# A new order of all jobs in an attention, RWKV and ternary FFN layer on eight cores

## The diff under test

Every job keeps its operations and buffers. JOB_TABLE is replaced: the same 861 jobs stand in another order, and most products go to another bank. In make_order a third number is kept with each product, the count of filled uses of its bank, which equals the second number here, as no values job has a bank. In the diff, "..." stands for table lines left out.

```diff
--- before.py
+++ after.py
@@ -86,69 +86,69 @@
 
 NTERMS = 3
 JOB_TABLE = """
-turn:pro0@0 ln:pro0 ln_apply:pro0 kv:0@1 turned:pro0 qT_copy:0 kv_mean:0 qT:0@2 raw:0@3 raw:1@4 kvT:0@5 flag_rows kv_scale:0 rotate:0 swap:0 rotate:1
-raw:2@6 ln:pro1 low:0 content:0:1@0 restack:0:0@1 swap:1 kvT_copy:0 restack:0:1@2 high:0 raw:3@3 content_high:0:1 content_low:0:1 stacked:0:0
-ln_apply:pro1 content:0:0@4 low:1 high:1 stacked:0:1 turn:pro1@5 swap:2 restack:0:2@1 rotate:2 content_low:0:0 content_high:0:0 rotate:3 turned:pro1
...
-piece:94@2 values:20 project_add:0 step:46@4 piece:95@5 step:47@1 join:9 acc:7 values:21 values:22 values:23 out:6@6 normalise:6 piece:96@4
-maximum:9@0 out:7@1 step:48@2 step:49@3 heads_copy:1 step:50@5 normalise:7 split:9 piece:97@6 heads:1@4 piece:98@1 piece:99@2 piece:100@0 step:51@3
-step:52@6 piece:101@4 piece:102@5 step:53@1 step:54@3 step:55@2 piece:103@6 piece:104@0 piece:105@1 ternary_load values:24 values:25 piece:106@4
-piece:107@5 piece:108@6 fill:15 piece:109@3 values:26 project:1@0 project_add:1 step:56@2 step:57@1 piece:110@4 piece:111@5 step:58@6 step:59@2
-join:10 ln:ffn1_0 step:60@3 step:61@0 piece:112@1 piece:113@6 piece:114@2 abs split:10 values:27 ln_apply:ffn1_0 scales acc:8 maximum:10@4 values:28
-values:29 step:62@5 step:63@3 mix_weights step:64@0 step:65@1 step:66@6 step:67@5 step:68@2 piece:115@3 piece:116@0 values:30 abs_sum@1 piece:117@4
-values:31 values:32 normalise:8 values:33 out:8@6 piece:118@5 step:69@1 piece:119@2 step:70@3 piece:120@0 step:71@4 acc:9 values:34 values:35
-piece:121@6 piece:122@1 piece:123@3 piece:124@5 piece:125@4 step:72@2 step:73@0 step:74@6 step:75@1 turn:ffn1_0@2 piece:126@3 piece:127@0 step:76@5
-step:77@6 join:11 turned:ffn1_0 values:36 values:37 piece:128@4 piece:129@1 piece:130@3 piece:131@5 piece:132@0 values:38 step:78@6 step:79@2
-gelu:0:1:0 piece:133@4 maximum:11@1 piece:134@3 piece:135@6 piece:136@5 gelu:0:1:1 hidden:0:1:0@2 hidden:0:1:1@0 hidden:0:1:2@4 split:11 piece:137@3
-piece:138@6 piece:139@2 piece:140@5 piece:141@0 gelu:0:1:2 gelu:0:1:3 hidden:0:1:3@1 step:80@4 step:81@3 step:82@6 out:9@1 ffn_add:0:1 ffn_out:0:1@2
...
-step:156@2 out:14@1 step:157@4 step:158@0 step:159@5 scan:1 values:75 acc:15 values:76 values:77 values:78 values:79 gelu_table ratio:1 out:15@6
-heads:3@1 project:3@3 heads_copy:3 turn:ffn2_1@2 turn:ffn1_2@4 turned:ffn2_1 hidden:2:1:0@0 turned:ffn1_2 hidden:2:1:1@5 hidden:2:1:2@6 gelu:2:1:0
-hidden:2:1:3@1 rwkv_add:1 ln:ffn2_1 normalise:14 normalise:15 ln_apply:ffn2_1 project_add:3 ln:ffn1_2 ln_apply:ffn1_2 gelu:2:1:1 gelu:2:1:2 gelu:2:1:3
-ffn_add:2:1 ffn_out:2:1@3 ln:rwkv_2 ln_apply:rwkv_2 clamp:2 turn:rwkv_2@2 rk:2@4 store:1 store:2 rv:2@0 turned:rwkv_2 exp_k:2 tanh:2 rr:2@5
-hidden:1:2:0@6 hidden:1:2:1@1 rwkv_out:2@3 hidden:1:2:2@2 hidden:1:2:3@4 gelu_table:2 gelu:1:2:0 gelu:1:2:1 gelu:1:2:2 gelu:1:2:3 turned:ffn2_2
-ffn_out:1:2@0 gelu:2:2:0 kv_mul:2 turn:ffn2_2@5 scan:2 hidden:2:2:0@6 hidden:2:2:1@1 hidden:2:2:2@3 ratio:2 rwkv_add:2 ln:ffn2_2 ln_apply:ffn2_2
-ffn_add:1:2 ffn_add:2:2 gelu:2:2:1 hidden:2:2:3@2 gelu:2:2:2 gelu:2:2:3 ffn_out:2:2@4
+ln:pro0 flag_rows turned:pro0 turn:pro0@0 qT:0@1 ln_apply:pro0 kv:0@2 raw:0@3 qT_copy:0 kv_mean:0 raw:1@4 raw:2@5 kv_scale:0 swap:0 swap:1
+content_fill rotate:0 rotate:1 kvT:0@6 kvT_copy:0 high:0 raw:3@0 content:0:1@1 ln:pro1 high:1 swap:2 stacked:0:0 stacked:0:1 restack:0:0@2
+content_high:0:1 content_high:0:0 low:0 stacked:0:2 turned:pro1 restack:0:1@3 restack:0:2@4 content:0:0@6 restack:0:3@2 turn:pro1@3 swap:3
...
+acc:6 values:17 out:5@0 piece:91@1 piece:92@5 piece:93@3 piece:94@4 piece:95@6 values:18 values:19 join:9 project:0@2 project_add:0 step:41@1
+piece:96@5 piece:97@3 piece:98@4 normalise:5 ternary_load fill:15 step:42@6 step:43@2 step:44@1 step:45@5 split:9 step:46@3 step:47@6 piece:99@4
+low:15 maximum:9@2 values:20 out:6@0 piece:100@1 piece:101@5 step:48@2 step:49@3 values:21 values:22 values:23 normalise:6 step:50@4 step:51@6
+step:52@2 step:53@1 piece:102@3 acc:7 step:54@5 step:55@0 step:56@4 step:57@6 piece:103@2 piece:104@3 piece:105@1 values:24 piece:106@2 values:25
+values:26 values:27 values:28 abs piece:107@3 scales step:58@1 step:59@5 piece:108@2 abs_sum@0 normalise:7 out:7@4 step:60@6 step:61@3 step:62@1
+piece:109@5 piece:110@0 piece:111@2 acc:8 values:29 join:10 step:63@6 step:64@4 step:65@3 values:30 heads_copy:1 values:31 piece:112@5 piece:113@1
+piece:114@0 maximum:10@2 heads:1@6 step:66@4 step:67@3 step:68@5 split:10 piece:115@1 piece:116@0 piece:117@2 piece:118@6 mix_weights piece:119@4
+step:69@3 piece:120@1 piece:121@5 values:32 values:33 piece:122@0 step:70@2 step:71@3 piece:123@6 project_add:1 values:34 values:35 step:72@4
+project:1@1 piece:124@5 piece:125@2 ln:ffn1_0 step:73@0 step:74@3 step:75@6 acc:9 piece:126@1 piece:127@4 join:11 ln_apply:ffn1_0 out:8@5 normalise:8
+step:76@0 split:11 step:77@2 step:78@3 values:36 values:37 values:38 step:79@6 piece:128@1 step:80@0 step:81@4 values:39 step:82@2 maximum:11@3
+step:83@5 piece:129@6 piece:130@0 turn:ffn1_0@4 values:40 turned:ffn1_0 values:41 piece:131@2 piece:132@5 piece:133@3 gelu:0:1:0 hidden:0:1:0@1
+hidden:0:1:1@4 piece:134@6 hidden:0:1:2@0 piece:135@2 piece:136@5 piece:137@3 piece:138@1 out:9@6 gelu:0:1:1 gelu:0:1:2 step:84@4 step:85@0
+normalise:9 hidden:0:1:3@2 step:86@5 piece:139@3 piece:140@1 piece:141@6 step:87@4 step:88@0 acc:10 piece:142@5 piece:143@3 step:89@4 join:12
...
+step:157@5 step:158@2 step:159@6 acc:15 values:76 ln_apply:ffn1_2 values:77 values:78 ffn_add:2:1 values:79 heads_copy:3 ln:rwkv_2 ln_apply:rwkv_2
+out:15@3 heads:3@4 turned:ffn2_1 turned:ffn1_2 turn:ffn2_1@0 project:3@1 gelu:2:1:0 turn:ffn1_2@5 clamp:2 hidden:2:1:0@2 hidden:2:1:1@6 kv_mul:2
+gelu:2:1:1 gelu:2:1:2 gelu:2:1:3 gelu:1:2:0 gelu:1:2:1 gelu:1:2:2 hidden:2:1:2@3 turned:rwkv_2 hidden:2:1:3@4 ffn_out:2:1@0 scan:2 hidden:1:2:0@1
+hidden:1:2:1@5 hidden:1:2:2@2 gelu_table hidden:1:2:3@6 turn:rwkv_2@3 store:1 ratio:2 rk:2@4 rr:2@0 rwkv_add:2 store:2 exp_k:2 ln:ffn2_2 tanh:2
+gelu:1:2:3 rv:2@1 rwkv_out:2@5 ffn_out:1:2@2 turn:ffn2_2@3 turned:ffn2_2 gelu:2:2:0 gelu:2:2:1 ln_apply:ffn2_2 hidden:2:2:0@4 hidden:2:2:1@1
+hidden:2:2:2@0 ffn_add:1:2 ffn_add:2:2 hidden:2:2:3@6 gelu:2:2:2 ffn_out:2:2@5 gelu_table:2 gelu:2:2:3
 """
 
 
@@ -157,7 +157,8 @@
 
 
 
-    order, where, had = [], {}, [0] * NBANK
+
+    order, where, had, given = [], {}, [0] * NBANK, [0] * NBANK
     for text in JOB_TABLE.split():
         text, _, bank = text.partition("@")
         kind, *at = text.split(":")
@@ -165,7 +166,8 @@
         order.append(job)
         if bank:
             had[int(bank)] += 1
-            where[job] = (int(bank), had[int(bank)])
+            given[int(bank)] += kind != "values"
+            where[job] = (int(bank), had[int(bank)], given[int(bank)])
     return order, where
 
 
@@ -321,12 +323,12 @@
         stored = sem("stored")
 
         def full(eng, *use):
-            b, n = WHERE[use]
+            b, _, n = WHERE[use]
             eng.wait_ge(full_[b], n)
             return shared[b]
 
         def read(eng, *use):
-            b, n = WHERE[use]
+            b, n, _ = WHERE[use]
             eng.wait_ge(read_[b], n)
 
         def freed(ins, *use):
```

More of the change, by code:

```diff
@@ L88 @@
 JOB_TABLE = """
-turn:pro0@0 ln:pro0 ln_apply:pro0 kv:0@1 turned:pro0 qT_copy:0 kv_mean:0 qT:0@2 raw:0@3 raw:1@4 kvT:0@5 flag_rows kv_scale:0 rotate:0 swap:0 rotate:1
-raw:2@6 ln:pro1 low:0 content:0:1@0 restack:0:0@1 swap:1 kvT_copy:0 restack:0:1@2 high:0 raw:3@3 content_high:0:1 content_low:0:1 stacked:0:0
-ln_apply:pro1 content:0:0@4 low:1 high:1 stacked:0:1 turn:pro1@5 swap:2 restack:0:2@1 rotate:2 content_low:0:0 content_high:0:0 rotate:3 turned:pro1
-restack:0:3@0 restack:1:0@2 raw:8@6 low:2 restack:1:1@5 stacked:0:2 stacked:0:3 swap:3 v:0@4 high:2 rotate:8 stacked:1:0 swap:8 stacked:1:1
@@ L93 @@
[L93 to L116, removed]
@@ L125 @@
-step:77@6 join:11 turned:ffn1_0 values:36 values:37 piece:128@4 piece:129@1 piece:130@3 piece:131@5 piece:132@0 values:38 step:78@6 step:79@2
-gelu:0:1:0 piece:133@4 maximum:11@1 piece:134@3 piece:135@6 piece:136@5 gelu:0:1:1 hidden:0:1:0@2 hidden:0:1:1@0 hidden:0:1:2@4 split:11 piece:137@3
-piece:138@6 piece:139@2 piece:140@5 piece:141@0 gelu:0:1:2 gelu:0:1:3 hidden:0:1:3@1 step:80@4 step:81@3 step:82@6 out:9@1 ffn_add:0:1 ffn_out:0:1@2
-step:83@5 step:84@0 piece:142@4 piece:143@3 step:85@6 values:39 join:12 acc:10 values:40 values:41 normalise:9 piece:144@5 ln:rwkv_0 step:86@2
@@ L129 @@
[L129 to L132, removed]
@@ L133 @@
-step:103@5 step:104@6 piece:160@1 piece:161@3 step:105@2 maximum:13@0 heads:2@5 piece:162@6 values:50 heads_copy:2 project:2@1 step:106@2 step:107@3
-split:13 project_add:2 step:108@5 step:109@6 step:110@0 step:111@1 ln:ffn1_1 piece:163@2 values:51 values:52 values:53 ln_apply:ffn1_1 piece:164@3
-piece:165@2 step:112@5 step:113@6 piece:166@0 piece:167@1 piece:168@3 step:114@5 values:54 step:115@2 kv_mul:0 values:55 step:116@6 acc:12
```

(57 more changed lines are left out.)

## The program it belongs to

```python
x = x + attn_a(_layernorm(x))     # 16 heads of 8 + 32 rope, causal softmax, T = 1024, C = 128
x = x + ffn(_layernorm(x))
x = x + attn_b(_layernorm(x))     # RWKV: k, v, r = mix(x) @ W; two scans over time; sigmoid(r) * wkv / wk
x = x + ffn(_layernorm(x))        # the same weights again

def _ternary(w):
    scale = jnp.maximum(jnp.mean(jnp.abs(w)), 1e-08)
    w_t = jnp.clip(jnp.round(w / scale), -1.0, 1.0)
    return w + jax.lax.stop_gradient(w_t - w)

def _L0_ffn_ref(x, W1, b1, W2, b2):
    h = jnp.einsum('bsd,fd->bsf', x, _ternary(W1)) + b1
    h = jax.nn.gelu(h, approximate=False)
    return jnp.einsum('bsf,df->bsd', h, _ternary(W2)) + b2
```

## Where the time went without the edit

| | before |
|---|---|
| time, median of 3 | 297.08 us (296.37 to 297.1) |
| profiled execution: its own time, span of the slowest core | 296.84 us, 294.8 us |
| spans of the eight cores | 286.8 to 294.8 us |
| TensorE matmul busy | 256.2 us (87%) |
| VectorE, ScalarE, GpSimd busy | 194.8, 161.0, 106.2 us |
| TensorE busy in 100:120, 120:140, 140:160 us | 19.41, 19.81, 19.93 us |
| TensorE busy in 160:180, 180:200, 200:220, 220:240 us | 17.34, 20.00, 20.00, 19.77 us |
| last products of attention (acc) | 249.35 to 250.33 us |

### One profiled run, no edit

How to read it: one execution, slowest core, us unless ns; L and a number is a source line. 1 busy time by engine, 2 the same in 40 slices (tenths; PEclk the granted TensorE clock), 3 DMA queues, 4 the chain that set the end, 5 groups by cost and what they waited for, 6 DMA issues and landing times. The chain is left out here.

```text
span 294.8 us, 5045 instructions; the slowest of 8 cores (286.8 to 294.8 us)
## 1 busy us (share of the span) xinstructions
PE 256.2 (87%) x1652; PEld 163.0 (55%) x1652; DVE 194.8 (66%) x589; ACT 161.0 (55%) x323; POOL 106.2 (36%) x124
## 2 busy tenths in 40 slices
PE   0798998769799799999999699999999999495696
PEld 0423644335455456667766277766667765273574
DVE  2245699799878878888888337867896771302730
ACT  2154989665436346656656355546877576322412
POOL 3196589994232860642169600000000030000300
PEclk9996999988999799999999699999999999657759
DMA  7440358389570284789100000000000000000001
GB/s 217 128 66 10 62 82 118 62 128 130 70 108 18 85 117 48 111 111 126 53 3 0 1 0 3 1 3 1 2 0 3 1 4 0 2 0 0 0 0 38
DMA packets 6633, 14.11 MB, mean 48 GB/s; under 512 B 1706, under 2 KB 2602, under 8 KB 6602
## 3 DMA queue, kind: packets, MB, share of 16 engines
q0 software_dynamic: 3344, 8.43, 20.6%
q1 hardware_dynamic: 2688, 4.40, 6.8%
q10 hardware_dynamic: 576, 0.97, 1.1%
HBM read 3.95 MB, written 0.26 MB: 14 GB/s over the span
## 5 line engine op out<-in xcount | busy, mean ns | idle before, releaser
L736 ACT ACTIVATE probs<-shared 128x512 f32<-128x512 f32 (+1 forms) x160 | 79.9, 561 | 51.4 <-PE shared L513 19.8
L912 DVE CUSTOM_DVE_ANT_0 shared<-shared,future_strip 128x128 f32<-128x128 f32 (+3 forms) x128 | 61.1, 502 | 16.6 <-PE shared L488 16.1
L508 PE MATMUL shared<-q,k 123*128 123x256 f32 x320 | 60.3, 307 | 3.5 <-DMA q<-m_parts 2.7
L488 PE MATMUL shared<-k,q 121*128 121x512 f32 (+2 forms) x192 | 61.6, 400 | 1.5 <-ACT qkvT L680 0.8
L508 PEld LDWEIGHTS shared<-q,k 123*128 123x128 f32 x320 | 47.4, 191 | 14.9 <-issue 6.8
L915 DVE TENSOR_REDUCE mx<-shared 128x1 f32<-128x512 f32 x64 | 44.0, 687 | 9.3 <-PE shared L488 8.7
L1072 POOL TENSOR_TENSOR rstd<-var_eps,half_neg 128x2 f32<-128x2 f32 (+1 forms) x10 | 8.8, 881 | 97.3 <-DVE var_eps L842 97.3
L533 PE MATMUL acc<-probs,v_all 128*32 128x256 f32 (+1 forms) x640 | 42.5, 370 | 0.7 <-ACT probs L736 0.7
L488 PEld LDWEIGHTS shared<-k,q 121*128 121x128 f32 x192 | 33.0, 194 | 17.6 <-issue 11.0
L533 PEld LDWEIGHTS acc<-probs,v_all 128*32 128x32 f32 x640 | 15.7, 110 | 18.4 <-issue 10.2
L467 PE MATMUL shared<-rope,pick 128*96 128x512 f32 x64 | 21.2, 462 | 4.4 <-DVE rope L894 1.7
(11 more groups left out here) (141 smaller groups left out, 369.4 us busy)
## 6 DMA issues: line engine op xcount, KB each, us to landing
q<-rope POOLq DMA_DIRECT2D x12, 256.0 KB, 5.6
k<-rope POOLq DMA_DIRECT2D x6, 256.0 KB, 7.5
k<-probs POOLq DMA_DIRECT2D x6, 256.0 KB, 6.2
table<-rope_table SPq DMA_DIRECT2D x2, 512.0 KB, 6.1
q<-cont SPq DMA_DIRECT2D x12, 64.0 KB
k<-cont SPq DMA_DIRECT2D x12, 64.0 KB
q<-cont POOLq DMA_DIRECT2D x12, 64.0 KB, 7.3
k<-cont POOLq DMA_DIRECT2D x12, 64.0 KB, 7.2
```

Of the source, the lines that this page charges most:

```text
L488: give(nc.tensor.matmul(ps[:, 0:wide], q_stack[i // HB][0:FLAG_ROW + 1, HG * g + h, i % HB * P:(i % HB + 1) * P], k_stack[kh][0:FLAG_ROW + ...
L508: ins = nc.tensor.matmul(ps[:, hh * Q:(hh + 1) * Q], k_stack[j // HB][0:NROW, h, j % HB * P:(j % HB + 1) * P], q_stack[c * Q // H][0:NROW, ...
L736: freed(nc.scalar.activation(dst, src, ACT.Exp, scale=SCALE), "step", n)
L912: ins = nc.vector.tensor_tensor_reduce(ps, ps, future_strip[:, H - width:H], 1.0, NEVER, ALU.add, ALU.max, accum_out=dst)
```

## Measured

Faster: a run takes 1.2% less time than it did.

The new order takes 0.9877 of the old one's time (95% interval 0.9835 to 0.9919), 1.2% less: 293.7 us for the old kernel's 297.38. The ratio rests on the three of the new kernel's 20 executions in which no core fell behind, 292.46 to 294.45 us. Over all 20 of each the median is 298.0 us for the new kernel and 297.38 for the old one, and the profiled execution, 299.22 us, is one of the longer ones.

What follows compares the result with a forecast made beforehand. TensorE was taken to set the pace from 100 to 250 us, job chains the tail. From 297.1 us, -5.4 for the ternary wait, +0.7 for the tail and zero for the start gave 292.4; predicted 292.5, between 287.5 and 298.0.

Steps and rivals of the forecast that it cites:

- The wait for the ternary weights: First hidden layer of the first FFN, at 162.0 us: TensorE's 2.66 us wait goes and its clock stays up, -5.4 us.
- the 12 us that the forecast counted: Ternary work on GpSimd: abs_sum stands 85 jobs ahead of its hidden layer instead of 49, starting some 12 us earlier.
- The tail: Tail, where every job hangs on a chain: hidden products, rwkv_out and the rr:2 order together cost +0.7 us.
- The hidden products that fill a gap of 2.94 us: Tail, before the turn of rwkv_2: unit 1's four hidden products take 3.8 us at low clock; chain loses 0.9 us.
- Putting the r product of the RWKV part ahead of its v product: Tail: rr:2 stands ahead of rv:2, so kv_mul and both scans start 1.71 us later.
- The start: 0 to 100 us, reordered throughout, with waits on four engines: counted as zero, with 3 us either way.
- The rival that I named: Two 5.4 us breaks open elsewhere, one in the start: 303.2 us, with one break 297.8; slower by over 0.3%: 0.21.

## Looking back

### Why the prediction was right in its number and wrong in its steps

I forecast 292.5 us between 287.5 and 298.0, faster. The measured ratio of 0.9877 gives 293.7 us, and the median over all executions, 298.0 us, is the upper end of that range. The number holds by luck: the saving that I booked didn't come, and one that I hadn't booked did.

**The main cause.** What the new order gains, it gains in the stretch from step 0 to step 32 of attention (69 to 119 us on core 0). Most of it lies in the first 100 us, which the forecast counted as zero, with 3 us either way, because its waits couldn't be added up. In this stretch TensorE idled 3.4 to 5.7 us before, for the small transfers of the row maxima (up to 3.0 us), for the copy of acc and for exp, and ran at 1.2 GHz for 3 to 17 us. In the new order pieces, raw products and steps are spread differently, no wait is over 0.3 us, and the clock stays at 2.4 GHz: 43.4 to 43.9 us instead of 49.2 to 54.9. With this stretch of the new order alone the old kernel took 289.5 us instead of 297.4. With this stretch alone put back the new one took 302.7. Not all of the 5 to 11 us are the waits. Cores whose clock wasn't already low when the stretch began took 49.2 to 54.9 us before, and such cores take 43.4 with the new middle. On four cores of the old kernel a low stretch of the clock of up to 17 us began ahead of step 0, and with the old start and the new middle four cores still had it and took 46.7 to 48.0 us.

**The wait for the ternary weights (forecast: gone, -5.4 us).** The wait went, as forecast: 2.66 us before, none after. The ternary work started 24.7 us ahead of its reader on core 1, where it was 12.2 on core 0 before, so the 12 us that the forecast counted came. The saving failed. I followed the ternary work only to its own reader and not to what else stands in GpSimd's queue. The power of the norm of ffn1_0 now stands behind the ternary work and mix_weights. VectorE waits for it 2.48 us, a step waits for VectorE 2.1 us, and 3.4 to 6.8 us at 1.2 GHz follow on seven of eight cores. The stage is no shorter: from step 64 to the last values core 1 takes 103.4 us, and took 102.7. With mix_weights moved behind that norm the wait is gone, this stage takes 99.7 to 99.8 us, and the kernel takes 289.25 us. The price was also read on one core: the low clock behind the old wait was 6.8 us long on core 0 and 3.4 us on the seven others.

**The tail (forecast +0.7 us).** The direction was right against the 35.7 us of six cores before (the eight now take 36.5 to 39.9), the terms were not. They were read on core 0, one of the two cores with a tail of 41.8 us, and so at the low clock. The hidden products that fill a gap of 2.94 us were to take 3.8 us, which would cost the chain 0.9. They ran at full clock, took 1.89 us and left 1.21 us of the gap. Putting the r product of the RWKV part ahead of its v product was to cost 1.71 us. From the last projection to rwkv_out 5.05 us pass now, and 4.19 passed on core 2 before, so it was 0.9. As two hidden products have left that place too, TensorE now waits 5.0 us ahead of rwkv_out, where it waited 2.3 to 3.3. Idle time in the whole tail hardly changed, 12.1 us against 11.7 to 12.1 on the six cores. What changed is the clock, which the forecast took as given. It is low for 20.5 us instead of 10.2 on six cores, and the tail takes 39.1 to 39.9 us there instead of 35.7. In return the 41.8 us form is gone.

**The start (part of the zero, within 3 us).** The range was too narrow: step 0 starts between 1.2 us earlier and 5.7 us later than the earliest and the latest before (68.1 and 70.2). There are two causes. On four cores VectorE waits up to 4.0 us for the second half of x, and on two of them a low stretch of 13.7 us of the clock follows (step 0 at 74.7 and 75.9 us). And the first rise of TensorE's clock comes at 42 us on one core instead of 20 (step 0 at 73.4). With the flag rows loaded later the first was gone and the second came on five of eight cores, and the kernel took 297.0 us. The old start had neither. Why the new order lets the clock rise so late isn't settled. No run varied it alone.

**The sum.** What I booked for the ternary weights came from elsewhere, with -5 to -11 us, and start, step 32 to 64 (+1.2 to +4 us) and tail took most of it back: in the profiled executions this stretch became 7.7 us shorter on average over the eight cores, and their mean span only 1.2 us (291.2 and 290.0). The rival that I named, breaks of the same kind that open elsewhere, one of them in the start, is what took it back. By the ratio it didn't decide the sign. Over all executions it left no gain.

The Trainium skill, page "TensorE: Matmul & The Clock Gate", section "Part 1: The HAM clock gate", says of the clock that "the default state is throttled, and activity releases the throttle". The trace agrees with the first half: the cores start with 1.06 us for a product of 512 columns that takes 0.59 us later. With the second it agrees only loosely: core 0 of the new kernel stayed at half speed to 42 us with TensorE busy for 33.2 of the last 34.0. The same part warns under its caveats that recorded clock events can't be fully trusted. Here the record and the durations agree on when the clock rises (42.2 us on core 0); what misleads is the stretch before the first record, where the view reads 1.00.

**Open.** Which moves within step 0 to step 32 are needed isn't known, only that moving three steps and two pieces is not enough and makes it worse (308.05 us). What gives the tail its short or its long form with the same jobs and the same idle time is open as well.

### What to carry to other kernels

Where a queue of one engine serves several chains, a job moved earlier delays all that stands behind it. Follow each later job on that engine to who waits for it before booking a wait as saved. Where the clock falls after waits, price a gap by the idle time and by the low stretch behind it, and read both on all cores, as the slowest one sets the time: the same tail with the same 12.1 us of idle time took 36.3 or 39.9 us.

### What the hardware showed that I had not expected

- Shortening one wait can make a kernel slower: with three steps behind five pieces the transfer wait on core 0 fell from 2.7 to 0.9 us in all, but TensorE's idle time didn't fall, the clock was low for 17 to 33 us of the stage instead of 3 to 17, and the kernel took 3.6% longer.
- TensorE can run at half speed from its first product at 8 us to 42 us with only 0.8 us of idle time between (core 0 of the new kernel), and the granted clock of the profile doesn't show it. The durations of equal products do.
- A low stretch can last while TensorE is busy without a break: with the old start and the new middle core 6 had a granted clock of 0.50 over 17.0 us, in all of which TensorE was busy.
- With the same program and inputs of the same shape, cores of one execution differ by 16 us (281.0 to 297.2), by the clock more than by waits: TensorE idles only 4.8 us more on the longest core than on the shortest.
